# Four graph layers on one core: the node stages of layers 0 and 3 shared between VectorE, ScalarE and GpSimd

### What is the reference?

```python
# 2048 nodes x 512 features, 32768 edges, float32; dst is sorted
edge_index = jnp.stack([src, dst])
deg = jnp.maximum(segment_sum(ones, dst), 1.0)
x = _layernorm(x + L0(x))    # L0: segment_sum(vals * (x @ weight.T)[dst], src)
x = _layernorm(x + L1(x))    # L1: msg = relu(x[src] + edge_attr @ W_e + b_e)
                             #     h = (1 + eps) * x + segment_sum(msg, dst)
                             #     silu(bn(silu(bn(h @ W1 + b1)) @ W2 + b2))
x = _layernorm(x + L2(x))    # L2: tensor product messages, segment_sum, out
x = _layernorm(x + L3(x))    # L3: mean = segment_sum(x[src], dst) / deg
                             #     h = x @ W_self.T + mean @ W_neigh.T + bias
                             #     layernorm(h) * gamma + beta
# _layernorm(x) = (x - mean) / sqrt(var + 1e-5), over the 512 features
```

### What does the change do?

- Layer 0's `acc` starts as a copy of the features, made by ScalarE, in place of VectorE's clear; so the sum `x + L0(x)` is complete when the last group is added.
- Layer 0's node stage: VectorE computes statistics, reciprocal and shift only; ScalarE applies scale and shift (`normed0`) into `x_res`; GpSimd adds `be` into eight `gath` buffers; SyncE stores them.
- GpSimd's clear for layer 1 goes. VectorE writes `(1 + eps) * x` into `acc` instead, and TensorE transposes `acc` straight away after layer 1's edges; the stage `own1` goes.
- Layer 3: `seen` (counts of edge ends) and the ones become float32r; the first two tiles are transposed from `acc` ahead of the degree count, and ScalarE's copies of `acc` go.
- Layer 3's node stage is written out for the 16 tiles: ScalarE applies both normalizations, GpSimd multiplies by gamma, VectorE keeps sums and statistics.

```diff
 # SyncE
+            for n in range(NT):
+                sp.wait_ge(sem("L0_y"), n + 1)
+                sp.dma_start(table[0][n * P:n * P + P, :], gath[n % H8][:, :]).then_inc(sem("L0_st"), 16)
...
 # GpSimd
-            pool.wait_ge(sem("L0_z"), NT)
-            pool.memset(acc[:, 0:NT * D], 0.0).then_inc(sem("s_az"), 1)
-            pool.wait_ge(sem("L0_st0"), 16 * (NT // 2))
-            gather(1, table[0], "L0_st1", 16 * (NT // 2), "add")
+            for n in range(NT):
+                pool.wait_ge(sem("L0_x"), n + 1)
+                if n == H8:
+                    pool.wait_ge(sem("L0_st"), 16 * H8)
+                pool.tensor_tensor(gath[n % H8][:, :], x_res[:, n, :], be[:, :], ALU.add).then_inc(sem("L0_y"), 1)
+            gather(1, table[0], "L0_st", 16 * NT, "add")
...
+            for n in range(NT):
+                pool.wait_ge(sem("L3_t"), n + 1)
+                t = t3[n % 2]
+                pool.tensor_tensor(t[:, :], t[:, :], gamma3, ALU.mult).then_inc(sem("L3_g"), 1)
...
 # ScalarE
+            nc.scalar.activation(acc[:, 0:NT * D], x_res[:, :, :].rearrange("p n d -> p (n d)"), ACT.Copy).then_inc(sem("L0_init"), 1)
...
+            def normed0(n):
+                act.wait_ge(sem("L0_sh"), n + 1)
+                nc.scalar.activation(x_res[:, n, :], acc_n[:, n, :], ACT.Identity, bias=sh0[:, n % 4:n % 4 + 1],
+                                     scale=sc0[:, n % 4:n % 4 + 1]).then_inc(sem("L0_x"), 1)
+
+            act.wait_ge(sem("L0_acc"), NG)
             high1(0, 0)
             small1(0, 0)
+            for n in range(NT):
+                root(0, n, n % 4)
+                if n > 0:
+                    normed0(n - 1)
+            normed0(NT - 1)
...
+            for n in range(NT):
+                if n + 2 < NT:
+                    turned3(n + 2)
+                root3(n, True)
+                if n > 0:
+                    root3(n - 1, False)
+                normed3(n)
+                if n > 0:
+                    output3(n - 1)
...
 # TensorE
+            pe.wait_ge(sem("L1_acc"), NG)
+            for n in range(NT):
+                wait(pe, sem("L1_hT"), n - 1)
+                for k in range(4):
+                    ins = nc.tensor.transpose(bank[n % 2][:, P * k:P * k + P], acc[:, n * D + P * k:n * D + P * k + P], ident[:, :])
+                ins.then_inc(sem("L1_ntr"), 1)
...
             pe.wait_ge(sem("L3_acc"), NG)
+            turn3(0)
+            turn3(1)
             for n in range(NT):
                 for half in range(2):
-                    ins = nc.tensor.matmul(bank[6][:, 2 * n:2 * n + 2], seen[:, n, P * half:P * half + P], ones2[:, :],
+                    ins = nc.tensor.matmul(bank[6][:, 2 * n:2 * n + 2], seen[:, n, P * half:P * half + P], ones_r[:, :],
...
 # VectorE
-            step(v.memset(acc[:, 0:NT * D], 0.0))
+            dve.wait_ge(sem("L0_init"), 1)
...
+            def moments0(n):
+                wait(dve, sem("norm_std"), n - 3)
+                step(v.bn_stats(stats[:, n % 4, :], acc_n[:, n, :]))
+                v.bn_aggr(mv[:, n % 4, :], stats[:, n % 4, :]).then_inc(sem("norm_mv"), 1)
+
+            def shift0(n):
+                k = n % 4
+                dve.wait_ge(sem("norm_std"), n + 1)
+                wait(dve, sem("L0_x"), n - 3)
+                step(v.reciprocal(sc0[:, k:k + 1], std[:, k:k + 1]))
+                v.scalar_tensor_tensor(sh0[:, k:k + 1], mv[:, k, 0:1], -1.0, sc0[:, k:k + 1], ALU.mult, ALU.mult)\
+                    .then_inc(sem("L0_sh"), 1)
+
+            for n in range(NT):
+                moments0(n)
+                if n > 0:
+                    shift0(n - 1)
+            shift0(NT - 1)
+            for n in range(NT):
+                dve.wait_ge(sem("L0_x"), n + 1)
+                v.tensor_scalar(acc_n[:, n, :], x_res[:, n, :], eps1[:, 0:1], None, ALU.mult).then_inc(sem("L0_own"), 1)
...
+            def residual3(n):
+                s = n % 2
+                dve.wait_ge(sem("L3_g"), n + 1)
+                wait(dve, sem("L3_y"), n - 1)
+                v.tensor_tensor(r3[s][:, :], t3[s][:, :], x_res[:, n, :], ALU.add).then_inc(sem("L3_r"), 1)
+                dve.wait_ge(sem("L3_r"), n + 1)
+                moments3(n, False, r3[s][:, :])
...
+            for n in range(NT):
+                sum3(n)
+                if n > 0:
+                    residual3(n - 1)
+                shift3(n, True)
+                if n > 0:
+                    shift3(n - 1, False)
+            residual3(NT - 1)
+            shift3(NT - 1, False)
```

More of the change, by code:

```diff
@@ L77, in expand, with half3 @@
     return ap.unsqueeze(axis).broadcast_to(shape[:axis] + [n] + shape[axis:])
+def half3(n, first):
+    return max(1, 2 * n) if first else min(2 * n + 3, 2 * NT)
 class Chain:
@@ L137, in build @@
         ones2 = sb("ones2", [P, 2])
+        ones_r = sb("ones_r", [P, 2], F32R)
         eps1 = sb("eps1", [P, 1])
         bn_in = sb("bn_in", [P, 36])
+        sc0 = sb("sc0", [P, 4])
+        sh0 = sb("sh0", [P, 4])
         bank = [ctx.enter_context(nc.psum_tensor(f"bank{k}", [P, 512], F32)) for k in range(8)]
@@ L240, in build @@
         dz = [wbuf[:, 5632 + D * k:5632 + D * (k + 1)] for k in range(2)]
-        dy = [be[:, :], wbuf[:, 6656:6656 + D]]
+        z3, t3, r3, y3 = ([gath[2 * k], gath[2 * k + 1]] for k in range(4))
+        st3 = sb("st3", [P, 4, 6], F32, s2d)
+        mv3 = sb("mv3", [P, 4, 2], F32, s2d)
+        std3 = sb("std3", [P, 4], F32, s2d)
+        sc3 = sb("sc3", [P, 4], F32, s2d)
+        sh3 = sb("sh3", [P, 4], F32, s2d)
         slot3 = sb("slot3", [P, 2, H8, SMALL], F32, s2d)
         oh3 = wbuf[:, 7168:8192].rearrange("p (k n) -> p k n", k=H8)
-        seen = sb("seen", [P, NT, 2 * P], F32, s2d)
+        seen = sb("seen", [P, NT, 2 * P], F32R, s2d)
         s2d.close()
@@ L330, in chunks @@
                     sp.dma_start(chunk[:, h], slots_d_v[:, bass.ds(H * H8, H8), :]).then_inc(sem(f"L1_chunk{h}"), 16)
-            turns(sp, TURNS, chunks)
+            chunks(0)
+            for n in range(NT):
+                sp.wait_ge(sem("L0_y"), n + 1)
+                sp.dma_start(table[0][n * P:n * P + P, :], gath[n % H8][:, :]).then_inc(sem("L0_st"), 16)
+            with sp.Fori(1, TURNS - 1) as i:
+                chunks(i)
+            chunks(TURNS - 1)
             sp.wait_ge(sem("L1_h2"), 16)
@@ L388, in _ @@
                 load((bias3, gamma3, beta3)[k], a[name], "s_w3")
[L390 to L397, removed]
+            for n in range(NT):
+                sp.wait_ge(sem("L3_y"), n + 1)
+                sp.dma_start(a["out"][n * P:n * P + P, :], y3[n % 2][:, :]).then_inc(sem(f"L3_st{n % 2}"), 16)
             for s in range(2):
@@ L464, in _ @@
             pool.wait_ge(sem("L2_hs"), 1)
-            pool.memset(seen[:, :, :], 0.0).then_inc(sem("s_az"), 1)
+            pool.memset(seen[:, :, :].bitcast(F32), 0.0).then_inc(sem("s_az"), 1)
             pool.wait_ge(sem("L2_hs"), NT)
@@ L570, in root @@
                 nc.scalar.activation(std[:, s:s + 1], mv[:, s, 1:2], ACT.Sqrt, bias=eps_ln[:, :]).then_inc(sem("norm_std"), 1)
[L572 to L579, removed]
             def small1(i, hh):
@@ L622, in high1 @@
                 nc.scalar.activation(parts[h][:, :, 0:EA], chunk[:, h, :, 0:EA], ACT.Copy).then_inc(sem("L1_high"), 1)
-            for s in range(2):
-                act.wait_ge(sem(f"L0_st{s}"), 16 * (NT // 2))
+            def normed0(n):
[3 more added lines that the diff above has]
+            act.wait_ge(sem("L0_acc"), NG)
             high1(0, 0)
             small1(0, 0)
+            for n in range(NT):
[3 more added lines that the diff above has]
+            normed0(NT - 1)
             high1(0, 1)
@@ L645, in _ @@
             turns(act, TURNS, edges1)
[L648 to L655, removed]
+            for n in range(NT):
+                act.wait_ge(sem("L1_ntr"), n + 1)
+                nc.scalar.activation(hT[:, :, n * P:n * P + P], bank[n % 2][:, :].rearrange("p (k n) -> p k n", k=4), ACT.Copy)\
+                    .then_inc(sem("L1_hT"), 1)
             def evac1(c):
@@ L884, in _, with turned3 @@
             turns(act, TURNS, edges3, first=2)
[L886 to L899, removed]
+            def turned3(n):
+                s = n % 2
                 act.wait_ge(sem("L3_ntr"), n + 1)
@@ L902, in turned3, with root3, normed3, output3 @@
                 nc.scalar.activation(dnT[s][:, 4:8, :], bank[2 * s][:, :], ACT.Copy).then_inc(sem("L3_nT"), 1)
[L904 to L922, removed]
+            def root3(n, first):
+                at = n % 2 + (0 if first else 2)
+                act.wait_ge(sem("norm_mv"), NORMS[3] + half3(n, first))
+                nc.scalar.activation(std3[:, at:at + 1], mv3[:, at, 1:2], ACT.Sqrt, bias=eps_ln[:, :])\
+                    .then_inc(sem("norm_std"), 1)
+            def normed3(n):
+                s = n % 2
+                act.wait_ge(sem("L3_sh"), half3(n, True))
+                wait(act, sem("L3_r"), n - 1)
```

(132 more changed lines are left out.)

### Where does the old version spend its time?

How to read it: one execution, slowest core, us unless ns; L and a number is a source line. 1 busy time by engine, 2 the same in 40 slices (tenths; PEclk the granted TensorE clock), 3 DMA queues, 4 the chain that set the end, 5 groups by cost and what they waited for, 6 DMA issues and landing times.

```text
span 2856.0 us, 49160 instructions
## 1 busy us (share of the span) xinstructions
PE 2445.0 (86%) x9404; PEld 1415.5 (50%) x9404; DVE 2051.8 (72%) x5476; ACT 1254.0 (44%) x3412; POOL 1426.4 (50%) x1428
## 2 busy tenths in 40 slices
PE   2977638888539999989987999999999977999986
PEld 1566512222126666544445777777777772333342
DVE  7599924444589999952115999999999974666648
ACT  1588700000026656632336777777777760111012
POOL 4777777777437666710011333333333316777710
PEclk9999969999869999999996999999999998999989
DMA  8422267777647777730003544444444417777731
GB/s 305 114 59 64 63 189 208 209 209 209 143 133 217 220 216 216 205 52 0 0 8 99 138 122 135 122 134 123 134 123 134 120 62 216 206 207 205 203 67 53
DMA packets 213286, 402.80 MB, mean 141 GB/s; under 512 B 99057, under 2 KB 100721, under 8 KB 213105
## 3 DMA queue, kind: packets, MB, share of 16 engines
q0 software_dynamic: 100352, 312.57, 39.4%
q1 hardware_dynamic: 104800, 75.34, 9.4%
q10 hardware_dynamic: 8080, 14.31, 1.4%
HBM read 337.74 MB, written 43.25 MB: 133 GB/s over the span
## 4 chain that ended last, share of the span: by engine, by line
PE 56%; DMA 11%; DVE 9%; issue 6%; DVEq 2%; ACT 1%; POOL 1%; SPq 0%; ACTq 0%; POOLq 0%
PE bank L1000 11%; PE bank L1210 9%; PE bank L1212 7%; DMA gath<-projected,idx 6%; PE bank L1060 4%; PE bank L1097 4%; PE bank L1084 4%; DMA gath<-nodes,idx 3%; PE bank L1182 2%; PE bank L1183 2%; PE bank L1170 2%; PE bank L1214 2%; PE bank L1034 2%; DVE msg L1515 2%; PE bank L1273 1%
## 5 line engine op out<-in xcount | busy, mean ns | idle before, releaser
L440 POOL DMA_INDIRECT gath<-nodes,idx x864 | 842.6, 975 | 729.8 <-issue 224.9
L1000 PE MATMUL bank<-gath,small 128*128 128x512 f32 x576 | 310.4, 635 | 107.1 <-DMA gath<-projected,idx 85.6
L792 ACT ACTIVATE scaled<-wbuf,slot 128x128 f32<-128x128 f32 x1152 | 364.0, 387 | 0.0
L1431 DVE TENSOR_TENSOR acc<-acc,bank 128x512 f32 x288 | 197.0, 684 | 213.3 <-PE bank L1000 212.3
L1000 PE MATMUL bank<-gath,wbuf 128*128 128x512 f32 x576 | 295.1, 622 | 48.9 <-DVE wbuf L1410 24.3
L427 POOL DMA_INDIRECT slots_by_dst<-stage_d,drow x256 | 272.2, 1063 | 115.5 <-issue 73.7
L440 POOL DMA_INDIRECT gath<-projected,idx x288 | 274.0, 951 | 88.4 <-PE bank L1000 56.4
L1212 PEld LDWEIGHTS bank<-prod,scaled 128*128 128x128 f32 x1728 | 238.3, 192 | 137.9 <-issue 137.9
L1210 PE MATMUL bank<-prod,scaled 128*128 128x512 f32 x576 | 294.2, 592 | 0.0
L1000 PEld LDWEIGHTS bank<-gath,small 128*128 128x128 f32 x576 | 88.7, 190 | 328.2 <-issue 242.0
L1212 PE MATMUL bank<-prod,scaled 128*128 128x128 f32 x1728 | 239.4, 275 | 0.0
(11 more groups left out here) (224 smaller groups left out, 4709.7 us busy)
## 6 DMA issues: line engine op xcount, KB each, us to landing
gath<-nodes,idx POOLq DMA_INDIRECT x864, 3.6
slots_by_dst<-pad_d SPq DMA_DIRECT2D x1, 11520.0 KB, 35.1
acc<-slots_by_dst SPq DMA_DIRECT2D x36, 320.0 KB, 3.2
last_parts<-last_hi SPq DMA_DIRECT2D x72, 128.0 KB
last_parts<-last_lo SPq DMA_DIRECT2D x72, 128.0 KB
stage_d<-in_edge_attr SPq DMA_DIRECT2D x32, 256.0 KB
gath<-projected,idx POOLq DMA_INDIRECT x288, 3.7
x_res<-in_x ACTq DMA_DIRECT2D x1, 4096.0 KB, 15.9
```

The source lines that it names most:

```text
L440: pool.indirect_dma_start(gath[k][:, :], None, source, bass.IndirectOffsetOnAxis(ap=idx[:, h, k:k + 1], axis=0))\
L792: nc.scalar.activation(scaled[j % 4][:, m, :], oh2[:, k, :], ACT.Copy, scale=y[:, m:m + 1])\
L1000: nc.tensor.matmul(bank[j // 2 % 4][:, :], oh[:, k, :], gath[k][:, :], start=j % 2 == 0, stop=j % 2 == 1)\
L1431: v.tensor_tensor(at, at, bank[j // 2 % 4][:, :], ALU.add).then_inc(sem(f"L{L}_acc"), 1)
```

### How long did it take before?

| what | value |
|---|---|
| median of 3 (lowest to highest) | 2856.59 us (2855.33 to 2858.28) |
| the profiled execution: its own time, its span | 2859.19 us, 2856.0 us |
| busy over the span: TensorE, VectorE, ScalarE, GpSimd | 86%, 72%, 44%, 50% |
| busy in 763-838 us (layer 0's node stage): TensorE, VectorE, ScalarE, GpSimd | 13.0, 57.9, 10.8, 14.4 us of 75 |
| busy in 1240-1258 us (layer 1's sums, turned): TensorE, VectorE, ScalarE | 13.4, 13.2, 9.6 us of 18 |
| busy in 2757-2856 us (layer 3's node stage): TensorE, VectorE, ScalarE, GpSimd | 69.6, 75.6, 25.1, 0 us of 99 |
| VectorE, 128x512: addition, statistics, three-operand operation | 684, 694, 750 ns |
| VectorE, 128x512: subtract and multiply by numbers of a row (L1455) | 546 ns (894 ns mean in layer 0) |
| VectorE, small: aggregate, reciprocal | 182, 131 ns |
| ScalarE: root of 128x1, copy of 128x512 | 295, 621 ns |

### What was expected?

The prediction took VectorE to pace layer 0's node stage and, after the change, TensorE layer 3's; savings of 28 + 4 + 6.5 + 13 = 51.5 us gave 2805 us, range 2793 to 2822.

### Did it help?

The kernel now needs 1.8% less time.

| | before | after |
|---|---|---|
| median of 4 (lowest to highest), us | 2857.44 (2855.33 to 2859.23) | 2806.16 (2803.46 to 2810.29) |
| ratio after/before, 95% interval | | 0.9822 (0.9805 to 0.9839) |
| the profiled execution: its own time, its span, us | 2859.19, 2856.0 | 2803.46, 2801.0 |

The medians differ by 51.3 us, and the interval of the ratio allows 46 to 56 us. The two spans differ by 55.0 us: the traced execution of before is a long one of its four, that of after the shortest.

A forecast was written before the change was run, and what follows sets the result against it.

The forecast's parts named there:

- Layer 0's stage, forecast 35 us: First node sum to layer 1's first message add: 22 us of nodes, 9 of products, about 4 until the add; 28 saved.
- the bound of 1.5 us: Layer 0's node stage: GpSimd's add should hide if it stays under 1.5 us.
- Layer 1's turn, forecast 4 us less: Layer 1's handover to its matrix product: without VectorE's sum, 18 us falls to about 14, 4 saved.
- the slow first transposes: Layer 1's handover: slow first transposes, added to four of 0.65 us for each of 16 nodes, make about 14 us.
- Layer 3's degree count, forecast 6.5 us less by one pass instead of two: Layer 3's degree count: 12.83 us in 64 passes; one pass instead of two gives about 6.5, so 6.5 saved.
- Layer 3's node stage, forecast 78 us with TensorE setting the pace at 4.4 us a node: First node sum to the end, 91.3 us: fifteen TensorE periods and a 12 us tail make 78, 13 saved.
- The sum, forecast 51.5 us: Whole kernel: savings of 28 + 4 + 6.5 + 13 us, each expected to reach the end because nothing overlaps the stages.

### Why was the prediction right, and where one step was not?

**The cause.** The time fell by 51.3 us mainly because two stages in which VectorE set the pace, and which nothing overlapped, lost work on that engine: layer 0's node stage went from 63.7 to 35.1 us and layer 3's from 91.3 to 74.8 us, 45 us together. With layer 3 put back alone the kernel took 2831.5 us, so layers 0 and 1 by themselves gained 24.8 us over the 2856.3 of before measured beside it; with layer 3 changed alone it gained 22.7 us over before. The two parts, 47.5 us, add up to about what they give together.

**Layer 0's stage, forecast 35 us.** It measured 35.1 us. Its terms held too: 20.7 us of statistics for 22, 10.5 us of products with 1+eps for 9, 3.9 us until the first message add for 4. The products came near by luck: twelve of them followed at 0.40 us, less than the 0.55 behind the forecast's 9 us, and the four beside GpSimd's additions lasted 1.48 to 1.57. GpSimd's additions of 1.25 to 1.44 us stayed under the bound of 1.5 us that the forecast named, and ScalarE's copy of the features, forecast as free, showed no cost (the sums were complete at 767.4 us, for 768.5 before). The change's own description, a stage spread over engines, is less than half of this gain: with normalization and addition of the bias back on VectorE the stage took 47.4 us and the kernel 2818.9, so the sharing is worth 12.3 of 28.5 us. The other 16.2 us come with the rest of the change, above all the sums that begin with the features: VectorE's walk over the 16 nodes fell from 56 to 36 us without any sharing; 6.4 us went into the new products, and the way to the first add shortened by 2.4. Of the 20 us in the walk the addition of x that is gone explains about 11 (16 times 0.69 us) and the normalization that lasted 6.11 us beside GpSimd's clear 5.6; the other 3.6 were not taken apart.

GpSimd's clear of before and that normalization overlap: the clear ran from 814.35 to 821.27 us and the normalization, otherwise 0.55 us, from 815.44 to 821.55. The Trainium skill, SBUF — State Buffer, section Who interferes with whom, says that a VectorE instruction in a 2-port mode, which `tensor_scalar` can enter, contends with GpSimd: whoever issues first gets the port pair that they share for the whole instruction, and the other fully blocks. This trace agrees: the normalization is a `tensor_scalar`, was issued 1.09 us after the clear, and its 6.11 us ended 0.28 us behind it; which mode it ran in, the trace does not show.

**Layer 1's turn, forecast 4 us less.** From the last sum to the product with W1 it took 11.4 to 12.5 us in the five kernels whose sums begin with (1+eps)x and 15.2 to 16.0 in the three others: 3.8 less on average. The forecast's two ends, 18 and 14 us, were both too long: 18 was the length of a window around the turn, which itself took 16.0 in that trace, and the slow first transposes that it added were missing in the kernel after, where the granted clock was 1.00 throughout (0.53 from 1244 to 1251 us in before). The product was moved and not dropped: it costs 10.5 us in layer 0's stage and saves about 4 here, besides the clear of `acc` that it made needless.

**Layer 3's degree count, forecast 6.5 us less by one pass instead of two.** The first traces of before and after gave 10.2 us (20.2 to 10.0). That is more than the forecast because the granted clock differed: 0.54 of the full 2.4 GHz in before's count, which from 2746 us on ran at 0.50, the lower level of 1.2 GHz, and 0.95 in after's; in the 2 us ahead of both it was 1.00. Over all traces taken the handover averages 18.5 us with the 64 records of float32 and 12.0 with the 32 of float32r: 6.5 us. At nearly one clock, 0.70 and 0.69, the records took 10.3 and 5.7 us.

**Layer 3's node stage, forecast 78 us with TensorE setting the pace at 4.4 us a node.** This is the step that failed, though it cost only 3 us: the stage took 74.8 us with a period of 4.11, and TensorE did not set it. The forecast compared each engine's own time per node and put the waits from engine to engine at nothing; and it added the transposes' 0.65 us in full to 3.70 us of matmuls, where TensorE's period in the trace is 3.87 us, since the records of the transposes overlap the end of the matmuls ahead of them. The pace came from a ring through three engines: ScalarE's normalization (0.82 us), GpSimd's product with gamma (1.28), VectorE's residual, statistics and next shift (1.9 with the gaps), and back to ScalarE. The shift stands behind the residual in VectorE's program, though the root that it needs was ready 1.4 us earlier; the other order was not run. With the product computed twice the period grew by 1.22 us to 5.33 and the kernel took 2822.6 us; with the product left out the period fell to 3.87 us, the stage to 68.3 and the kernel to 2795.1 (one execution each). The tail, from the last node sum to the end, was 13.7 us where 12 had been forecast, so in the forecast's 78 us a period 0.3 us too long stood beside a tail 1.7 us too short.

**The sum, forecast 51.5 us.** The stages of the first traces of before and after add up to 59.7 us (28.5 + 4.5 + 10.2 + 16.5), and 55.0 were left in the spans, mainly because the 1490 us between layer 1's product and layer 3's last sum were 5.2 us longer. That stretch lies between 1486.5 and 1494.2 us in eight traces; whether the new code adds something to it or executions just differ stays open. With 6.5 us for the count and 3.8 for the turn, the averages over the traces, the sum is 55.3 us, within the 46 to 56 that the interval of the ratio allows. The closeness of 51.5 to 51.3 is therefore in part luck.

### What carries over to other kernels?

Where a stage stands alone between two others and one engine sets its pace, count that engine's work per tile and ask first which of it can go, then which can move: here what was dropped and rearranged on VectorE gave more than the sharing (16.2 and 12.3 us). After a tile's work is spread over engines, add up the loop from an engine back to itself as well as each engine's busy time; the ring of 4.11 us was longer than TensorE's 3.87. A stage of 10 to 20 us in which TensorE's granted clock falls in one trace and not in the next, as in the degree count here, needs several traces before its gain is named.

### What did the runs show of the hardware?

- GpSimd's issue of a gather, normally 0.95 us, took longer beside VectorE's float32 products with 1+eps: the first gather of layer 1 lasted 2.87 us in the kernel after and ended at 798.78, just behind the last product (798.66). With normalization and bias back on VectorE it began earlier among the products, lasted 6.18 us, and the first add waited for it; there it ended 2.15 us behind the last product, and what held it that long is not shown.
- GpSimd's additions and VectorE's products slowed each other: beside an addition a product lasted 1.48 to 1.57 us, without one they followed at 0.40 us, and three of the additions beside products took 1.44 us for 1.26.
- GpSimd's 128x512 float32 product took 1.27 us, VectorE's addition of that shape 0.69: 1.84 times. The Trainium skill, GPSIMD Engine Reference, section 4.1 Engine selection, puts two-input operations at about twice VectorE's time; the trace agrees.
- ScalarE's root and its normalization with scale and shift alternate for 16 nodes with one table load of 1.28 us ahead of the first root, and none between them.
